# Beginning the first expert blocks' transfers inside the first route

## The chip, the cores and the metric

One core of a Trainium2 chip runs the whole program. The metric is the device time of one execution in microseconds (us). The engines are TensorE (PE), VectorE (DVE), ScalarE (ACT), GpSimd (POOL) and SyncE (SP), each with an instruction stream of its own; they meet through semaphores. SP and ACT issue plain DMAs, POOL issues the indirect ones (gathers and scatters of rows).

## The reference

3125 tokens of 256 numbers go through four layers, each added to its input: graph sums with a node MLP, a mixture of 16 experts, graph sums over the 32 largest features, and a mixture of 8 experts. The change touches the first mixture of experts and the routing that both mixtures share:

```
logits = x @ gate_w + gate_b                    # 3125 x 16
vals, idx = top_k(logits, 2); w = softmax(vals)
h = relu(x @ w1[e] + b1[e])                     # 256 -> 512
y = h @ w2[e] + b2[e]                           # 512 -> 256
out = layernorm(x + sum_k w[k] * y[idx[k]])
```

Only the two chosen experts of each token are needed, so the kernel sorts token-expert pairs into blocks of 128 that share one expert.

## The kernel before

The kernel is a sequence of stages, each a block of five engine programs: set-up, graph sums O0 with the node MLP, route r0, experts e0, sparse products m0, graph sums O1, route r1, experts e1. After each stage end_step (L219) clears the stage's semaphores, and a barrier of all engines stands between stages (L223; the end of a block, seen in the trace under the line that opens its ExitStack, L1601 for the routes and L1812 for the experts, has one more, before which each engine executes a DRAIN).

*route* (L1595) turns the top-2 lists into a token list. DVE marks each token's experts (hot), a scan and three PE products with ones count them (ps_total, ps_at), and a chain of small DVE operations rounds the counts up to blocks (cnt, end, start: L1745 to L1749). With the rows' places known, five iterations follow (L1760): DVE builds two one-hot tiles (in_block L1764, in_place L1768, in a ring of three), ACT scales one of them (named L1693), PE multiplies them (L1670) into ps_token, which holds for each block its 128 tokens. After the loop DVE computes block_expert, the expert of each block, in four operations (L1771 to L1775), waits for PE, and writes the token list (L1777, one PE transpose, L1785). POOL only makes constants at the start. SP has no program in r0; in r1 it loads all weights of e1 (`beside`).

*experts* (L1805) runs 64 blocks in e0, four buffers deep (BLOCKS = 4). For block b: SP reads the block's expert from block_expert and loads its weights W1 and W2, 512 KB each (L1864, L1867); in the first round also the bias rows of all experts into NR, 2 MB (L1869). ACT copies the block's token column into idx (L1977), POOL gathers the 128 rows (L1890). PE turns the rows (L604), ACT copies them (L1983), PE does the first layer (L1935), ACT the activation (L1991), PE the second layer (L1949), DVE adds the bias (L2031), SP stores. PE's order is: turn of block b+1, first layer of b, second layer of b-1. A buffer's next weights wait for the products of the block four before (mm1, mm2). In its first round POOL issues four gathers and then sets sumT to zero for a later stage (L1893). e1 keeps all weights on chip and has its own paths; its use of experts is not changed beyond names.

Of the kernel before, what the change touches and what calls it, by code (L numbers as in the profile page):

```python
# [7 lines left out]
P = 128  # L8
F32 = mybir.dt.float32
# [6 lines left out]
ds = bass.ds  # L16
# [20 lines left out]
def build(nc, a, out):  # L37
# [163 lines left out]
    with ExitStack() as ctx:  # L201
# [1393 lines left out]
        def route(tag, E, NB, logits=None, beside=None):  # L1595
# [5 lines left out]
            with ExitStack() as c:  # L1601
                hot = sb(tag + "hot", [P, 2, T, E], F32, c)
# [9 lines left out]
                tmp = sb(tag + "tmp", [P, 2, T, E], F32, c)  # L1612
# [6 lines left out]
                in_block = sb(tag + "in_block", [P, 3, TU, 2, NB], F32, c)  # L1619
                in_place = sb(tag + "in_place", [P, 3, TU, 2, P], F32, c)  # L1620
                named = sb(tag + "named", [P, 3, TU, 2, NB], F32, c)
                iota_bk = sb(tag + "iota_bk", [P, NB], F32, c)
                blk_ge = sb(tag + "blk_ge", [1, NB, E], F32, c)
                blk_f = sb(tag + "blk_f", [1, NB], F32, c)
# [10 lines left out]
                RING = 3  # L1635
# [7 lines left out]
                if beside:  # L1643
                    @block.sync
                    def _(sp):
                        beside(sp)
# [50 lines left out]
                def _(dve):  # L1697
# [51 lines left out]
                    link(nc.vector.tensor_tensor(start[:], end[:], cnt[:], ALU.subtract))  # L1749
# [21 lines left out]
                    link(nc.vector.tensor_scalar(blk_f[:], iota_bk[0:1, :], float(P), None, ALU.mult))  # L1771
                    link(nc.vector.tensor_tensor(blk_ge[:], blk_f[:].unsqueeze(2).to_broadcast([1, NB, E]),
                                                 end[0:1, :].unsqueeze(1).to_broadcast([1, NB, E]), ALU.is_ge))
                    link(nc.vector.tensor_reduce(blk_f[:], blk_ge[:], AX_X, ALU.add))
                    nc.vector.tensor_scalar(block_expert[:, 0:NB], blk_f[:], float(E - 1), None, ALU.min)  # L1775
# [3 lines left out]
                    if of_probs:  # L1779
                        nc.vector.tensor_scalar(unused[:], ps_c[:, 0:NB], 0.5, float(NO_ROW), ALU.is_lt, ALU.mult)  # L1780
                        link(nc.vector.tensor_scalar(place[:], ps_c[:, 0:NB], 1.0, 0.0, ALU.subtract, ALU.max))
                        nc.vector.tensor_scalar(token[:, 0:NB], place[:], 1, None, ALU.arith_shift_right)
                        nc.vector.tensor_tensor(dest[:], place[:], unused[:], ALU.add)
                    else:
                        nc.vector.tensor_scalar(token[:, 0:NB], ps_c[:, 0:NB], 1.0, 0.0, ALU.subtract, ALU.max)  # L1785
# [19 lines left out]
        def experts(tag, E, F, NB, w1, b1_cols, w2, b2, func, on_chip=None, b2_home=None, shift=None, ending=None):  # L1805
# [6 lines left out]
            with ExitStack() as c:  # L1812
                xs = sb(tag + "xs", [P, BU, D], F32, c)
                xT = sb(tag + "xT", [P, BU, K2, P], F32, c)
                W1 = sb(tag + "W1", [P, BU, K2, F], F32, c)
                W2 = sb(tag + "W2", [P, BU, FJ, D], F32, c) if not on_chip else None
# [3 lines left out]
                b2_rows = b2_home or sb(tag + "b2_rows", [P, E, D], F32, c)  # L1820
# [3 lines left out]
                rows_in = [held_sem(f"{tag}rows_in{s}") for s in range(BU)]  # L1824
                w1_in = [sem(f"{tag}w1_in{s}") for s in range(BU)]
                w2_in = [sem(f"{tag}w2_in{s}") for s in range(BU)]
                stored = [(held_sem if on_chip else sem)(f"{tag}stored{s}") for s in range(BU)]
                w1_copied = sem(tag + "w1_copied")
                b2_in, idx_ready, turned, xT_ready, mm1, hid_ready, mm2, y_ready = (sem(tag + n) for n in (
                    "b2_in", "idx_ready", "turned", "xT_ready", "first_done", "hidden_ready", "second_done", "y_ready"))  # L1830
# [22 lines left out]
                def _(sp):  # L1853
# [4 lines left out]
                    def body(i, first):  # L1858
                        for s in range(BU):
                            b = i * BU + s  # L1860
                            e = expert_of(sp, b)
                            if not first:
                                sp.wait_ge(mm1, b + 1 - BU)
                            sp.dma_start(W1[:, s, :, :], w1[ds(e, 1), :, :].rearrange("a (k p) f -> p (a k) f", p=P)).then_inc(w1_in[s], 16)  # L1864
                            if not first:
                                sp.wait_ge(mm2, b + 1 - BU)
                            sp.dma_start(W2[:, s, :, :], w2[ds(e, 1), :, :].rearrange("a (j p) d -> p (a j) d", p=P)).then_inc(w2_in[s], 16)  # L1867
                            if first and s == 0:
                                sp.dma_start(b2_rows[:, 0:E, :], b2.rearrange("(a e) d -> a e d", a=1).to_broadcast([P, E, D])).then_inc(b2_in, 16)  # L1869
                            if not first:  # L1870
                                store(b - BU, s)
# [14 lines left out]
                def _(pool):  # L1886
                    def body(i, first):
                        for s in range(BU):
                            hold(pool, "pool", idx_ready, i * BU + s + 1)
# [82 lines left out]
                def _(act):  # L1972
                    def index(b, s, first):

                        if not first:
                            act.wait_ge(turned, b + 1 - BU)
                        nc.scalar.activation(idx[:, s:s + 1], token[:, ds(b, 1)], ACT.Copy).then_inc(idx_ready, 1)  # L1977
# [17 lines left out]
                    def body(i, first, final=False):  # L1995
                        for s in range(BU):
# [3 lines left out]
                            if not (final or on_chip):  # L2000
                                index(b + BU, s, False)
                            hidden(b, s, first)

                    if not on_chip:
                        for s in range(BU):
                            index(s, s, True)
# [399 lines left out]
        route("r0", E0, NB0)  # L2406
        end_step()
        experts("e0", E0, F0, NB0, a["L0_ffn_w1"], b1_cols0, a["L0_ffn_w2"], a["L0_ffn_b2"], ACT.Relu, b2_home=NR, shift=FFN_B)
        end_step()
# [5 lines left out]
        with ExitStack() as c_later:  # L2415
# [10 lines left out]
            route("r1", E1, NB1, logit1, beside)  # L2426
# [22 lines left out]
```

## Time and profile before

| | before |
|---|---|
| median of 3 runs | 1465.14 us (1461.52 to 1465.9) |
| span of the profiled execution | 1461.7 us (the page gives no time around it) |
| PE busy | 1127.2 us, 77% |
| DVE, ACT, POOL busy | 805.1, 406.9, 744.1 us |
| first route r0 | about 493.4 to 520.9 us of the span |
| experts e0 | about 521.7 to 778 us |

The span runs from the first to the last instruction. Times of instructions are counted from its start. A mean granted clock of 1.00 is TensorE's full 2.4 GHz, 0.50 its lower level. Names such as POOLq mean the engine's instruction queue; a DRAIN is an instruction there and does not count as busy time. The rows of a gather land some us after its instruction on POOL ends.

### The profile page before, as it was taken

Reading aid. Unit: us, or ns where it says so; the run is one execution under the profiler, and the core shown is the slowest. Engines: PE = TensorE matmul, PEld = TensorE weight load, DVE = VectorE, ACT = ScalarE, POOL = GpSimd, SP = SyncE. Lnnn points to the kernel's source line nnn. Section 1 sums busy time; section 2 is a strip of 40 time slices with the busy share of each in tenths; the row PEclk is TensorE's granted clock in tenths of the full one; section 3 lists DMA queues with packets and bytes.
Section 4 is the critical chain, followed back from the end, with each engine's and each line's share of the span. In section 5 each row is a group of like instructions: output and inputs, shape, how many; then the busy total and the mean of one; then the engine's idle time right before and its main releaser. Section 6 shows DMA issues by size and latency. Waiting matters only on the chain. (4 is left out here: it accounts for less than half of the span.)

```text
span 1461.7 us, 27478 instructions
## 1 busy us (share of the span) xinstructions
PE 1127.2 (77%) x7229; PEld 963.8 (66%) x7230; DVE 805.1 (55%) x2677; ACT 406.9 (28%) x1281; POOL 744.1 (51%) x819
## 2 busy tenths in 40 slices
PE   1479988998997469999993766748888897488880
PEld 0478888887886269999992333327767786477660
DVE  7476888888656621111114889837776334733335
ACT  3201212222223224444443444340000011344330
POOL 6677777777400042222225555347667772077770
PEclk9998999999998589999996899955589895689995
DMA  5655555555300069999992222143333342333337
GB/s 181 168 152 137 139 142 148 145 142 142 100 10 15 11 236 351 349 353 353 348 346 92 80 79 79 50 154 107 101 97 109 115 116 74 120 120 97 96 97 267
DMA packets 186763, 219.96 MB, mean 150 GB/s; under 512 B 69103, under 2 KB 148503, under 8 KB 186382
## 3 DMA queue, kind: packets, MB, share of 16 engines
q1 hardware_dynamic: 148240, 125.81, 26.8%
q0 software_dynamic: 32352, 87.30, 20.5%
q10 hardware_dynamic: 6046, 5.40, 1.2%
q8 instruction: 52, 0.85, 0.2%
q14 instruction: 73, 0.60, 0.1%
HBM read 187.33 MB, written 32.19 MB: 150 GB/s over the span
## 5 line engine op out<-in xcount | busy, mean ns | idle before, releaser
L773 POOL DMA_INDIRECT O0G<-n_rows,src_tab x260 | 266.8, 1026 | 90.0 <-issue 86.9
L773 POOL DMA_INDIRECT O1G<-sparse_rows,src_tab x188 | 180.4, 960 | 106.5 <-issue 89.8
L1890 POOL DMA_INDIRECT e0xs<-token_rows,e0idx x64 | 60.5, 945 | 194.5 <-ACT e0idx L1977 192.5
L792 PE MATMUL O0ps_sums<-O0OH,O0G 128*128 128x80 f32 x1040 | 138.9, 291 | 16.9 <-DMA O0G<-n_rows,src_tab 15.9
L2031 DVE TENSOR_TENSOR e0ys<-e0ps_y,NR 128x256 f32<-128x256 f32 x64 | 27.2, 425 | 221.1 <-PE e0ps_y L1949 221.1
L792 PEld LDWEIGHTS O0ps_sums<-O0OH,O0G 128*128 128x128 f32 x1040 | 131.5, 205 | 23.1 <-issue 19.4
L792 PEld LDWEIGHTS O1ps_sums<-O1OH,O1G 128*128 128x128 f32 x752 | 118.4, 244 | 19.6 <-issue 17.2
L792 PE MATMUL O1ps_sums<-O1OH,O1G 128*128 128x80 f32 x752 | 119.0, 328 | 15.3 <-DMA O1G<-sparse_rows,src_tab 8.8
L1935 PE MATMUL e0ps_h<-e0xT,e0W 128*128 128x128 f32 x1024 | 127.2, 279 | 1.8 <-DMA e0W<-in_L_ffn_w 1.8
L1935 PEld LDWEIGHTS e0ps_h<-e0xT,e0W 128*128 128x128 f32 x1024 | 121.8, 195 | 2.1 <-DMA e0W<-in_L_ffn_w 2.1
L1949 PE MATMUL e0ps_y<-e0W,e0hidT 128*128 128x256 f32 x512 | 121.4, 381 | 0.0
L1949 PEld LDWEIGHTS e0ps_y<-e0W,e0hidT 128*128 128x128 f32 x512 | 93.1, 192 | 10.0
L1991 ACT ACTIVATE e0hidT<-e0ps_h,b_cols 128x128 f32<-128x128 f32 x256 | 73.0, 368 | 94.0 <-PE e0ps_h L1935 94.0
L2196 PE MATMUL m0ps_d<-m0w_dense,m0nT 128*128 128x512 f32 x100 | 59.4, 724 | 46.2 <-ACT m0nT L2163 46.2
L1898 POOL DMA_INDIRECT e1xs<-token_rows,token x56 | 54.5, 973 | 51.0 <-POOLq L223 34.2
L2076 POOL DMA_INDIRECT m0Y<-expert_out,m0gidx x50 | 50.7, 1015 | 56.7 <-ACT m0gidx L2070 46.9
L1446 PE MATMUL O0ps<-O0hT,w_mlp 128*128 128x128 f32 x400 | 60.4, 299 | 10.8 <-ACT O0hT L1421 10.8
L1903 POOL DMA_INDIRECT placed_rows<-e1ys,dest x56 | 57.6, 1029 | 18.6 <-issue 14.0
L880 DVE TENSOR_TENSOR adj<-adj,O0ps_adj 128x200 f32 x132 | 48.0, 364 | 34.5 <-issue 16.8
L2296 ACT ACTIVATE O1nT<-O1ps_n 128x256 f32<-128x256 f32 x25 | 9.6, 383 | 203.2 <-PE O1ps_n L604 203.2
L1407 ACT ACTIVATE O0yT<-O0ps,b_mlp 128x128 f32<-128x128 f32 x100 | 31.1, 362 | 122.7 <-PE O0ps L1446 118.8
L979 PE MATMUL O1ps_part<-O1adj_more,NR 128*128 128x304 f32 x200 | 63.9, 473 | 0.0
(371 smaller groups left out, 2396.9 us busy)
## 6 DMA issues: line engine op xcount, KB each, us to landing
e0W<-in_L_ffn_w SPq DMA_DIRECT2D x128, 512.0 KB, 5.9
O0EA<-in_edge_attr SPq DMA_DIRECT2D x97, 128.0 KB, 2.9
expert_out<-e0ys SPq DMA_DIRECT2D x64, 128.0 KB, 5.4
O0G<-n_rows,src_tab POOLq DMA_INDIRECT x260
e1W_all<-in_L_ffn_w SPq DMA_DIRECT2D x16, 256.0 KB, 5.6
n_rows<-NR SPq DMA_DIRECT2D x5, 640.0 KB
token_rows<-O0N SPq DMA_DIRECT2D x25, 128.0 KB, 2.5
m0own<-token_rows SPq DMA_DIRECT2D x25, 128.0 KB, 2.7
```

The lines of the kernel that those rows point to most:

```text
L773: pool.indirect_dma_start(out=self.G[:, s, k, :], out_offset=None, in_=self.rows_dram, in_offset=bass.IndirectOffsetOnAxis(ap=src_tab[:, g ...
L792: last = nc.tensor.matmul(self.ps[o % 2][0:rows.shape[1], half * P:half * P + WINDOW], rows, self.OH[:, h, k, 0:WINDOW], start=(k == 0), s ...
L979: last = nc.tensor.matmul(self.ps_part[:, 0:MORE_W], NR[:, t, half * P:(half + 1) * P], self.adj[:, c, t, 0:MORE_W], start=(t == 0), stop= ...
L1446: last = nc.tensor.matmul(ps_l[:, m * P:(m + 1) * P], w_mlp[:, l, k, m * P:(m + 1) * P], hT[:, s, k, :], start=(k == 0), stop=(k == K2 - 1))
L1890: pool.indirect_dma_start(out=xs[:, s, :], out_offset=None, in_=token_dram, in_offset=bass.IndirectOffsetOnAxis(ap=idx[:, s:s + 1], axis=0 ...
L1898: pool.indirect_dma_start(out=xs[:, b % BU, :], out_offset=None, in_=token_dram, in_offset=bass.IndirectOffsetOnAxis(ap=token[:, b:b + 1], ...
L1903: pool.indirect_dma_start(out=placed_dram, out_offset=bass.IndirectOffsetOnAxis(ap=dest[:, b:b + 1], axis=0), in_=ys[:, b % BU, :], in_off ...
L1935: last = nc.tensor.matmul(ps_h[:, s % 2, j * P:(j + 1) * P], W1[:, s, k, j * P:(j + 1) * P], xT[:, s, k, :], start=(k == 0), stop=(k == K2 ...
L1949: last = nc.tensor.matmul(ps_y[:, s % 2, 0:D], hidT[:, s, j, :], rows, start=(j == 0), stop=(j == FJ - 1))
L1991: last = nc.scalar.activation(hidT[:, s, j, :], ps_h[:, s % 2, j * P:(j + 1) * P], func, bias=b1_cols[:, ds(e * FJ + j, 1)])
L2076: pool.indirect_dma_start(out=self.Y[:, s, k, :], out_offset=None, in_=ys_dram, in_offset=bass.IndirectOffsetOnAxis(ap=self.idx[:, s, k:k ...
L2196: nc.tensor.matmul(ps_d[:], nT[:, s, k, :], w_dense[:, k, :], start=(k == 0), stop=False)
```

## The change

A class FirstBlocks owns the row, weight and semaphore objects of e0's first four blocks, and lives from before r0 to after e0. In r0 SP gets a program: it issues the bias rows at once, waits for block_expert, and issues the eight weight loads of blocks 0 to 3. POOL, after its constants, waits for the token list and issues the four gathers. e0 leaves these out in its first round; its POOL begins with the clearing of sumT, and ACT no longer copies the first four index columns. In both routes block_expert is found early: DVE turns the row of block ends into a column (multiply with the identity, reduce), compares each block's start with each end on 16 (8) partitions, PE sums over partitions with ones, and DVE writes block_expert inside the first of the five iterations. The four old operations go. The route's larger scratch tiles (hot, tmp, in_block, in_place, named) are placed in sumT, which is free there.

```diff
+        class FirstBlocks:
+            def load(self, sp, expert_ready):
+                sp.dma_start(self.b2_rows[:, 0:self.E, :], ...).then_inc(self.b2_in, 16)
+                sp.wait_ge(expert_ready, 1)
+                for s in range(BLOCKS):
+                    e = sp.value_load(block_expert[0:1, s:s + 1], min_val=0, max_val=self.E - 1)
+                    self.load_block(sp, s, e)          # W1 and W2 of buffer s
+            def fetch(self, pool):
+                for s in range(BLOCKS):
+                    pool.indirect_dma_start(out=self.xs[:, s, :], out_offset=None, in_=token_dram,
+                                            in_offset=bass.IndirectOffsetOnAxis(ap=token[:, s:s + 1], axis=0)).then_inc(self.rows_in[s], 16)
@@ route, sync
+                        if ahead:
+                            ahead.load(sp, s_expert)
@@ route, gpsimd, after the constants
+                    if ahead:
+                        pool.wait_ge(s_out, 1)
+                        ahead.fetch(pool)
@@ route, tensor, after ps_at
+                    pe.wait_ge(s_past, 1)
+                    nc.tensor.matmul(ps_t[0:1, P:P + NB], ones[0:E, 0:1], past_end[:], start=True, stop=True).then_inc(s_before, 1)
@@ route, vector
-                    link(nc.vector.tensor_tensor(start[:], end[:], cnt[:], ALU.subtract))
+                    nc.vector.tensor_tensor(start[:], end[:], cnt[:], ALU.subtract)
+                    link(nc.vector.tensor_tensor(end_diag[:], end[0:E, :], ident[0:E, 0:E], ALU.mult))
+                    link(nc.vector.tensor_reduce(end_col[:], end_diag[:], AX_X, ALU.add))
+                    nc.vector.tensor_scalar(past_end[:], iota_bk[0:E, :], float(P), end_col[:, 0:1], ALU.mult, ALU.is_ge).then_inc(s_past, 1)
@@ in the loop over the five iterations
-                    (the four operations of L1771 to L1775 behind the loop)
+                        if i == 0:
+                            dve.wait_ge(s_before, 1)
+                            nc.vector.tensor_scalar(block_expert[:, 0:NB], ps_t[0:1, P:P + NB], float(E - 1), None, ALU.min).then_inc(s_expert, 1)
@@ the token list
+                        nc.vector.tensor_scalar(token[:, 0:NB], ...).then_inc(s_out, 1)
@@ experts, sync and gpsimd, first round
+                            if first:
+                                continue
@@ experts, scalar
-                        for s in range(BU):
-                            index(s, s, True)
```

## Rows read from the trace of the kernel before

**Rows 1.** Windows of 20 us: busy time and (instructions) of each engine, granted clock, DMA share, GB/s
```profile
520.00:540.00 20.00, 7.51 (x38) 6.74 (x39) 0.51 (x2) 2.84 (x13) 14.14 (x7) 0.69 0.83 289
...
560.00:580.00 20.00, 20.00 (x139) 18.53 (x138) 2.12 (x5) 8.96 (x34) 4.79 (x6) 1.00 1.04 357
```
**Rows 2.** Waits, 520 to 810 us: who waited for whom, us, times, longest
```profile
PE e0ps_x L604 <- DMA e0xs<-token_rows,e0idx: 10.3, 2, 7.4
...
PE e0ps_h L1935 <- DMA e0W<-in_L_ffn_w: 1.8, 1, 1.8
```
**Rows 3.** Timeline, two blocks in the middle of e0
```profile
639.80 1.95 PE L1935 MATMUL e0ps_h<-e0xT,e0W 128*128 128x128 f32 x16
...
643.53 1.95 PE L1935 MATMUL e0ps_h<-e0xT,e0W 128*128 128x128 f32 x16
```
**Rows 4.** Timeline, end of r0, start of e0: start, length, instruction, [idle before <- releaser]
```profile
505.50 1.48 DVE L1768 TENSOR_TENSOR r0in_place<-iota_w,r0part 128x1280 f32<-128x1280 f32 x1
...
507.24 12.74 PE L1670 MATMUL r0ps_token<-r0in_place,r0named 128*64 128x128 f32 x100 [6.06 <-ACT r0named L1693]
...
520.66 0.23 DVE L1785 TENSOR_SCALAR token<-r0ps_turned 128x64 int32<-128x64 f32 x1 [0.37 <-PE r0ps_turned L1674]
521.66 0.48 ACT L1977 ACTIVATE e0idx<-token 128x1 int32<-128x1 int32 x4 [5.86 <-PEq L223]
...
522.72 0.98 POOL L1890 DMA_INDIRECT e0xs<-token_rows,e0idx  x1 [28.16 <-ACT e0idx L1977]
...
524.00 0.95 POOL L1890 DMA_INDIRECT e0xs<-token_rows,e0idx  x1 [0.30 <-issue]
...
526.50 0.94 POOL L1890 DMA_INDIRECT e0xs<-token_rows,e0idx  x1 [0.30 <-issue]
...
527.43 8.44 POOL L1893 MEMSET sumT<- 128x9984 f32 x1
...
527.99 0.69 PE L604 MATMUL e0ps_x<-ident,e0xs 128*128 128x128 f32 x2 [7.37 <-DMA e0xs<-token_rows,e0idx]
...
531.62 0.69 PE L604 MATMUL e0ps_x<-ident,e0xs 128*128 128x128 f32 x2 [2.94 <-DMA e0xs<-token_rows,e0idx]
...
532.10 3.07 PE L1935 MATMUL e0ps_h<-e0xT,e0W 128*128 128x128 f32 x16
...
542.71 1.95 PE L1935 MATMUL e0ps_h<-e0xT,e0W 128*128 128x128 f32 x16
```
**Rows 5.** Timeline, DVE at the place of the new operations, in r0 and in r1
```profile
501.29 0.57 DVE L1751 TENSOR_TENSOR r0at<-r0ps_at,r0start 128x400 f32<-128x400 f32 x1 [1.90 <-PE r0ps_at L1664]
...
1256.58 0.37 DVE L1751 TENSOR_TENSOR r1at<-r1ps_at,r1start 128x200 f32<-128x200 f32 x1 [0.49 <-PE r1ps_at L1664]
```
**Rows 6.** Line L1601, end of r0: operation xcount, ns min/median/max, first and last start
```profile
L1601 POOLq DRAIN  x1: 524/524/524, 494.1 to 494.1; - x1
...
L1601 DVEq DRAIN  x1: 240/240/240, 520.7 to 520.7; - x1
```
**Rows 7.** POOL's DRAIN at three stage ends, its last indirect DMA (timeline), and SP's load
```profile
387.84 0.95 POOL L773 DMA_INDIRECT O0G<-n_rows,src_tab  x1 [0.30 <-issue]
...
L1214 POOLq DRAIN  x1: 21087/21087/21087, 373.2 to 373.2; - x1
...
757.03 0.94 POOL L1890 DMA_INDIRECT e0xs<-token_rows,e0idx  x1 [2.79 <-ACT e0idx L1977]
...
L1812 POOLq DRAIN  x1: 8730/8730/8730, 757.0 to 757.0; - x1
...
1425.75 0.98 POOL L1903 DMA_INDIRECT placed_rows<-e1ys,dest  x1 [0.30 <-issue]
...
L1812 POOLq DRAIN  x1: 11872/11872/11872, 1424.1 to 1424.1; - x1
...
1427.90 0.37 SPq L2381 DMA_DIRECT2D NR<-placed_rows  x1
```
**Rows 8.** DMA issues, 1240 to 1290 us: operation, count, median us to landing
```profile
e1xs<-token_rows,token POOLq DMA_INDIRECT x9, 3.3
```

More of the change, by code:

```diff
@@ L1592, in finish, with route @@
                 nc.vector.reciprocal(deg_inv[:], deg_inv[:])
-        def route(tag, E, NB, logits=None, beside=None):
+        def route(tag, E, NB, logits=None, beside=None, ahead=None):
             with ExitStack() as c:
-                hot = sb(tag + "hot", [P, 2, T, E], F32, c)
                 both = sb(tag + "both", [P, E, T + 1], F32, c)
@@ L1618, in route, with in_sums @@
                 part = sb(tag + "part", [P, 2, T, 2], F32, c)
-                in_block = sb(tag + "in_block", [P, 3, TU, 2, NB], F32, c)
-                in_place = sb(tag + "in_place", [P, 3, TU, 2, P], F32, c)
-                named = sb(tag + "named", [P, 3, TU, 2, NB], F32, c)
+                RING = 3
+                free_rows, taken = sumT[:].rearrange("p h w -> p (h w)"), [0]
+                def in_sums(*sizes):
+                    first = taken[0]
+                    taken[0] += int(np.prod(sizes))
+                    assert taken[0] <= 3 * WIN
+                    names = "abcd"[:len(sizes)]
+                    return free_rows[:, first:taken[0]].rearrange(f"p ({' '.join(names)}) -> p {' '.join(names)}", **dict(zip(names, sizes)))
+                in_block, named = in_sums(RING, TU, 2, NB), in_sums(RING, TU, 2, NB)
+                in_place = in_sums(RING, TU, 2, P)
+                hot, tmp = in_sums(2, T, E), in_sums(2, T, E)
                 iota_bk = sb(tag + "iota_bk", [P, NB], F32, c)
-                blk_ge = sb(tag + "blk_ge", [1, NB, E], F32, c)
-                blk_f = sb(tag + "blk_f", [1, NB], F32, c)
+                end_diag = sb(tag + "end_diag", [E, E], F32, c)
+                end_col = sb(tag + "end_col", [E, 1], F32, c)
+                past_end = sb(tag + "past_end", [E, NB], F32, c)
                 ii = sb(tag + "ii", [P, NB], I32, c)
@@ L1641, in route @@
                 TE = T * E
-                if beside:
+                if beside or ahead:
                     @block.sync
                     def _(sp):
-                        beside(sp)
+                        if beside:
+                            beside(sp)
+                        if ahead:
+                            ahead.load(sp, s_expert)
                 @block.gpsimd
@@ L1803, in wait, with __init__, load_block, experts @@
                 eng.wait_ge(self.loaded, 32 * self.E)
-        def experts(tag, E, F, NB, w1, b1_cols, w2, b2, func, on_chip=None, b2_home=None, shift=None, ending=None):
+        class FirstBlocks:
+            def __init__(self, tag, c, E, F, w1, w2, b2, b2_rows):
+                self.E, self.w1, self.w2, self.b2, self.b2_rows = E, w1, w2, b2, b2_rows
+                self.xs = sb(tag + "xs", [P, BLOCKS, D], F32, c)
+                self.W1 = sb(tag + "W1", [P, BLOCKS, K2, F], F32, c)
+                self.W2 = sb(tag + "W2", [P, BLOCKS, F // P, D], F32, c)
+                self.rows_in = [held_sem(f"{tag}rows_in{s}") for s in range(BLOCKS)]
+                self.w1_in = [held_sem(f"{tag}w1_in{s}") for s in range(BLOCKS)]
+                self.w2_in = [held_sem(f"{tag}w2_in{s}") for s in range(BLOCKS)]
+                self.b2_in = held_sem(tag + "b2_in")
+            def load_block(self, sp, s, e):
+                sp.dma_start(self.W1[:, s, :, :], self.w1[ds(e, 1), :, :].rearrange("a (k p) f -> p (a k) f", p=P)).then_inc(self.w1_in[s], 16)
+                sp.dma_start(self.W2[:, s, :, :], self.w2[ds(e, 1), :, :].rearrange("a (j p) d -> p (a j) d", p=P)).then_inc(self.w2_in[s], 16)
+            def load(self, sp, expert_ready):
+                sp.dma_start(self.b2_rows[:, 0:self.E, :], self.b2.rearrange("(a e) d -> a e d", a=1).to_broadcast([P, self.E, D])).then_inc(self.b2_in, 16)
+                sp.wait_ge(expert_ready, 1)
[6 more added lines that the diff above has]
+                                            in_offset=bass.IndirectOffsetOnAxis(ap=token[:, s:s + 1], axis=0)).then_inc(self.rows_in[s], 16)
+        def experts(tag, E, F, NB, w1, b1_cols, w2, b2, func, on_chip=None, ahead=None, shift=None, ending=None):
             BU = BLOCKS_LATE if on_chip else BLOCKS
@@ L1812, in experts @@
             with ExitStack() as c:
-                xs = sb(tag + "xs", [P, BU, D], F32, c)
+                xs = ahead.xs if ahead else sb(tag + "xs", [P, BU, D], F32, c)
                 xT = sb(tag + "xT", [P, BU, K2, P], F32, c)
-                W1 = sb(tag + "W1", [P, BU, K2, F], F32, c)
-                W2 = sb(tag + "W2", [P, BU, FJ, D], F32, c) if not on_chip else None
+                W1 = ahead.W1 if ahead else sb(tag + "W1", [P, BU, K2, F], F32, c)
+                W2 = ahead.W2 if ahead else None
                 hidT = sb(tag + "hidT", [P, BU, FJ, P], F32, c)
@@ L1819, in experts @@
                 idx = None if on_chip else sb(tag + "idx", [P, BU], I32, c)
-                b2_rows = b2_home or sb(tag + "b2_rows", [P, E, D], F32, c)
+                b2_rows = ahead.b2_rows if ahead else sb(tag + "b2_rows", [P, E, D], F32, c)
                 ps_x = pb(tag + "ps_x", [P, 2, 512], c)
@@ L1972, in _, with index @@
                 def _(act):
-                    def index(b, s, first):
-                        if not first:
-                            act.wait_ge(turned, b + 1 - BU)
+                    def index(b, s):
+                        act.wait_ge(turned, b + 1 - BU)
                         nc.scalar.activation(idx[:, s:s + 1], token[:, ds(b, 1)], ACT.Copy).then_inc(idx_ready, 1)
@@ L2000, in body @@
                             if not (final or on_chip):
-                                index(b + BU, s, False)
+                                index(b + BU, s)
                             hidden(b, s, first)
-                    if not on_chip:
-                        for s in range(BU):
-                            index(s, s, True)
                     xT_copy(0, 0, True)
@@ L2405, in build @@
         end_step()
[L2406 to L2409, printed above, removed]
+        with ExitStack() as c_first:
+            first_blocks = FirstBlocks("e0", c_first, E0, F0, a["L0_ffn_w1"], a["L0_ffn_w2"], a["L0_ffn_b2"], NR)
+            route("r0", E0, NB0, ahead=first_blocks)
+            end_step()
+            experts("e0", E0, F0, NB0, a["L0_ffn_w1"], b1_cols0, a["L0_ffn_w2"], a["L0_ffn_b2"], ACT.Relu, ahead=first_blocks, shift=FFN_B)
+            end_step()
         sparse_products()
@@ L2424, in beside @@
                 sp.wait_ge(pads_in, 32)
-            route("r1", E1, NB1, logit1, beside)
+            route("r1", E1, NB1, logit1, beside=beside)
             end_step()
```

35 lines of the change are left out of this document (13 added, 22 removed).

## Prediction

> **What bounds the kernel now.** Read the whole-core page first, then the stretch that the change touches: the first route ("r0") and the first expert stage ("e0", 64 blocks). In windows of 20 us e0 runs with PE busy for the full 20 us at granted clock 1.00 and 357 GB/s of DMA once it is under way [rows 1]. DMA looks full too, so the list of waits decides: in the whole stage PE waits 10.3 us for gathered rows and 1.8 us for weights, nothing else for a DMA [rows 2]. Those waits lie at the start. In steady state the first layer of one block starts 3.73 us after that of the block before (639.80, 643.53) [rows 3], and PE has no gap. So e0 ends as late as its first undisturbed block starts, plus a fixed number of periods. That block is block 2: its first layer starts at 542.71 [rows 4]. I write every gain as a shift of that point, since all that follows (57 more blocks, then three stages) stands behind PE's chain and moves with it.
>
> How the point comes about [rows 4]: the token list is ready at 520.66 + 0.23 = 520.89; an all-engine barrier ends the route and ACT runs again at 521.66; POOL starts the first gather at 522.72; PE turns block 0 at 527.99. Ahead of block 0's first layer PE's program has the turn of block 1, whose rows (issued at 524.00) let it go only at 531.62; the first layer follows at 532.10, at a low clock (mean granted clock of the window 0.69 [rows 1]). Block 1 then waits for its weights, and block 2 starts at 542.71. From first turn to block 2: 14.72 us.
>
> **The change, part by part.**
>
> *Bias rows and weights, moved ahead.* SP gets 2 MB of bias at the route's start, and 8 weight loads of 512 KB once the experts of the blocks are known. That is when DVE has done the first in_place (505.50 + 1.48 = 506.98 [rows 4]) plus one 0.2 us instruction. 4.2 MB at the 357 GB/s of [rows 1] take 11.8 us, so with 2 us for SP's register loads all lands near 521, while PE and DVE are busy with the one-hot products until 507.24 + 12.74 = 519.98 [rows 4]. The loads use no engine but SP, whose queue holds nothing else in the route. I cost them at nothing; the cover is the 13 us between 507 and 520, and if it were gone, block 1 would wait for weights as it does now. What it removes: that 1.8 us wait, the low clock after it, and the DMA load that made the second gather late.
>
> *Finding the expert early.* Three small DVE instructions (about 0.2 us each, 0.6 us) go ahead of L1751, where DVE stands idle 1.90 us for PE [rows 5]; hidden. One PE product and one DVE instruction of 0.2 us follow; PE has nothing to do until 507.24, and the first iteration's products, at the low clock, take longer than DVE's two operations. The four old instructions at the end of DVE's loop lay beside PE's products (PE ends 519.98). Sum 0. The second route gets these too; its DVE idles 0.49 us at the same place [rows 5], so at worst 0.1 us is lost. The scratch moved into sumT changes no shape: 0.
>
> *First four gathers, moved into the route.* This is the part that I distrust. Before, POOL issues them behind the barrier, from 522.72 to 526.50 + 0.94, one every 1.26 us [rows 4], and nobody waits for POOL. Now POOL waits for the token list, issues four gathers, and only then meets the barrier that all five engines wait at. Start: 520.89 plus the 0.8 us that POOL now takes from ACT's index (about 521.9) to its gather at 522.72 [rows 4], so 521.7; the last starts at 525.5 and ends at 526.4. At each end of a block of engine programs every engine executes a DRAIN. DVE's ends with its last instruction (240 ns from 520.7), POOL's with its small route work took 524 ns [rows 6]. But where indirect DMAs stand before it, POOL's DRAIN goes on long after the last one: ends at 394.3 against a last gather that ends at 388.8 (5.5 us), at 765.8 against 758.0 (7.8 us), at 1436.0 against 1426.7 (9.2 us); these are the shortest, the middle and the longest of five such places [rows 7]. Before, these tails lie where POOL has nothing to do and other engines end the stage much later. Now the tail stands on the path. No row shows a barrier that really waited for it, so the bounds are 0 and 9.2 us; I take 7.8, the middle row, which is also a gather of the same tile. DRAIN ends at 526.4 + 7.8 = 534.2; from DVE's DRAIN end (520.94) to ACT's first instruction is 0.72 us, so the engines start e0 at 534.9, where they started at 521.66.
>
> The Trainium skill speaks against my tail: "Perfetto Trace Analysis", DMA Instruction — SWDGE, says that the profiler's end of such a DMA is the end of descriptor generation and that data moves after it, and "DMA: Bandwidth & Descriptors", Anatomy of one DMA, gives about 2.0 us of fixed cost for that. As an estimate from that page a DRAIN would end at 528.4, block 2 would start at 537.8 and the sum would be about -4.4 us; this is near the first rival below, which is priced from rows. The trace does not agree: SP issues the load that waits for the last scatters at 1427.90 [rows 7], and the DRAIN behind those scatters runs 8 us longer.
>
> *The start of e0 afterwards.* Rows and weights of four blocks are there, so PE turns block 0 at 534.9 and no DMA holds blocks 0 to 3. Two turns of 0.69 us each, ACT's copy of the first beside the second; first layer of block 0 at +1.45. It takes 3.07 as before at the low clock: +4.5. Turn 0.4, block 1 at about +4.95; block 2 one period later, +8.7 (8.2 if the clock rises sooner, 10.5 if it falls back as before). That replaces 14.72: the waits saved are worth 6.0 us. Block 2 starts at 534.9 + 8.7 = 543.6 against 542.71: +0.9 us.
>
> *What is late next.* POOL in e0 now begins with the memset of sumT (8.44 us [rows 4]), then the gather of block 4 at +8.6. Before, four gathers stood ahead of it and still block 4's rows had about 10 us. PE wants to turn block 4 just ahead of block 3's first layer, +8.7 + 3.73 - 0.2 = +12.2. A lightly loaded gather lands 3.3 us after issue [rows 8]: +11.9, no wait. Under load block 0's took 5.3 (522.72 to 527.99): a wait of 1.7. By then two 512 KB loads and a store are in flight; I take 0.5, nearer the light row.
>
> Sum: 0 (early expert) + 0.9 (drain tail 7.8 and barrier against waits saved) + 0.5 (block 4) = +1.4 us. On the profiled execution's 1461.7 us of span that is 1463.1; the runs' median, 1465.14, lies 3.4 above that span (the page gives nothing of what surrounds it, and the lowest run, 1461.52, is about the span), so I add the sum to the median: 1466.5 us. A measurement of this kernel tells about 0.3%, 4.4 us, from no change, so this is "no change": some 14 us of earlier transfers, taken back by a barrier that waits for POOL.
>
> **Rivals.**
>
> 1. *The barrier does not wait for a tail, only for the rows to land.* For it: no row shows a barrier held by the tail. Against: the five DRAIN rows. Last gather issued 525.5, landed 3.3 us later at 528.8, engines start at 529.5, block 2 at 538.2: -4.5 us; with no wait at all (527.1), -6.9. With 0.5 for block 4, -4.0 to -6.4; I take 1459.9. The two pages of the Trainium skill that point this way are named above.
>
> 2. *POOL's order makes it slower.* One mechanism, at POOL: the tail is the longest row's 9.2, and behind it come the memset and then block 4's gather, on a DMA that is loaded again. Block 2 at 526.4 + 9.2 + 0.7 + 8.7 = 545.0, +2.3 us; the gather lands 5.3 to 7.6 after issue (e0's second gather needed 7.6, 524.00 to 531.62 [rows 4]), so PE waits 1.7 to 4.0: +4.0 to +6.3, about 1470.3 us. It decides from a landing of about 3.6 us on. For it: POOL's program order. Against: only one block's weights are under way then, where before there were four and the bias.
>
> 3. *The weights are not early.* If SP's program starts late (expert known after 515, say) the loads collide with the gathers, and the waits of [rows 2] other than the first (10.3 - 7.4 + 1.8 = 4.7 us) come back behind the drain: +5 to +6, also near 1470. Against it: every input of the expert is there by 502, and SP is idle.
>
> **How the numbers follow.** Forecast 0.62, rival 1 0.20, rival 2 0.14, rival 3 0.04. The likeliest one's own range follows from tails of 5.5 to 9.2: 1464 to 1468. Rival 1 brings the low end to 1459, rival 2 the high end to 1470; what is outside is the no-tail end and the worst of rivals 2 and 3. Rival 1 straddles the 4.4 us, most of it beyond once its no-wait end counts: faster 0.16. Of rivals 2 and 3 most is beyond: slower 0.15. The rest, 0.69, is within 0.3%.
>
> **What would show it.** In the changed trace: POOL's DRAIN at the end of the first route ending 5 to 9 us after the fourth gather, and PE's first turn of e0 only after it (near 535), with weight loads between 508 and 521; then no PE wait on weights, and block 2's first layer within 2 us of 542.7 in that trace's own time from the route's start. PE's first turn before 530 proves the tail wrong; a PE wait of over 1.5 us on rows at block 4 means rival 2; weight loads starting after 515 mean rival 3. The prediction is wrong if block 2 starts more than 4 us from where it started.

## The result, and the profile after

The changed kernel takes 1458.9 us (median of 20 runs), the kernel before 1462.64 us (20 runs). The ratio is 0.9973 with a 95% interval of 0.9961 to 0.9985: 3.9 us faster, between 2.2 and 5.7. The forecast was no change. The trace comes close to the first rival, which priced a barrier that waits only until the rows have landed at -4.0 to -6.4 us.

The profiled execution of the changed kernel spans 1459.9 us, against 1461.7. The two spans can't be subtracted for the change: the stage in front of the route, which nothing touches, ended 5.85 us later in this execution (the first route's first instruction on POOL starts at 499.29, against 493.44 in the profile of before). So I count from that start, and to the first layer of block 3, which stands behind the turn of block 4 and so holds any wait for block 4's rows. Block 3 of e0 starts at 548.49 in the view below, 49.20 us after the route's start; before, it started at 546.44 in that profile's time, 53.00 us after. That is -3.8 us. The two lines of before:

```profile
493.44 0.19 POOL L1650 IOTA r0ii<- 128x64 int32 x1 [104.65 <-SPq L1601]
546.44 1.95 PE L1935 MATMUL e0ps_h<-e0xT,e0W 128*128 128x128 f32 x16
```

The timeline of the changed kernel, end of r0 and start of e0 (start, length, instruction, idle before and releaser), which answers to [rows 4]. Here and below the lines between those shown are left out:

```profile
499.29 0.20 POOL L1662 IOTA r0ii<- 128x64 int32 x1 [107.58 <-POOLq L223]
507.07 0.57 DVE L1771 TENSOR_TENSOR r0at<-r0ps_at,r0start 128x400 f32<-128x400 f32 x1 [1.28 <-PE r0ps_at L1679]
512.67 0.20 DVE L1792 TENSOR_SCALAR block_expert<-r0ps_total 1x64 int32<-1x64 f32 x1
513.01 13.31 PE L1687 MATMUL r0ps_token<-sumT 128*64 128x128 f32 x100 [5.69 <-ACT sumT L1710]
513.87 0.42 SPq L1837 DMA_DIRECT2D e0W<-in_L_ffn_w  x1
520.38 0.41 SPq L1838 DMA_DIRECT2D e0W<-in_L_ffn_w  x1
527.01 0.23 DVE L1803 TENSOR_SCALAR token<-r0ps_turned 128x64 int32<-128x64 f32 x1 [0.37 <-PE r0ps_turned L1691]
527.51 0.98 POOL L1849 DMA_INDIRECT e0xs<-token_rows,token  x1 [27.10 <-DVE token L1803]
531.30 0.95 POOL L1849 DMA_INDIRECT e0xs<-token_rows,token  x1 [0.30 <-issue]
535.42 8.42 POOL L1939 MEMSET sumT<- 128x9984 f32 x1 [3.18 <-POOLq L223]
535.46 1.09 PE L604 MATMUL e0ps_x<-ident,e0xs 128*128 128x128 f32 x4 [8.48 <-PEq L223]
536.68 3.75 PE L1981 MATMUL e0ps_h<-e0xT,e0W 128*128 128x128 f32 x16
540.65 2.31 PE L1981 MATMUL e0ps_h<-e0xT,e0W 128*128 128x128 f32 x16
544.00 0.95 POOL L1936 DMA_INDIRECT e0xs<-token_rows,e0idx  x1 [0.15 <-issue]
544.75 1.95 PE L1981 MATMUL e0ps_h<-e0xT,e0W 128*128 128x128 f32 x16
548.27 0.38 PE L604 MATMUL e0ps_x<-ident,e0xs 128*128 128x128 f32 x2
548.49 1.95 PE L1981 MATMUL e0ps_h<-e0xT,e0W 128*128 128x128 f32 x16
```

Line L1601 of it, 500 to 540 us (ns min/median/max, first and last start), which answers to [rows 6]:

```profile
L1601 DVEq DRAIN  x1: 258/258/258, 527.0 to 527.0; - x1
L1601 POOLq DRAIN  x1: 7357/7357/7357, 527.3 to 527.3; - x1
```

POOL's DRAIN begins at 527.3 and lasts 7.36 us, but most of that is the four gathers. It ends at 534.66; the last gather ends at 531.30 + 0.95 = 532.25. The tail is 2.4 us, not 7.8. In the trace's DMA records the last packet of POOL's own queue ends at 534.12, so for 1.9 us of the tail the rows are still moving and 0.5 us lie behind their landing. All engines wait for it: PE's first turn is released by the barrier at 535.46 and not by a DMA, and PE waits for no rows and no weights in all of e0, where it waited 10.3 and 1.8 us [rows 2].

Two windows of the changed kernel that answer to [rows 1]. The first holds 5.85 us more of the route than its counterpart of before, so its busy times can't be compared; PE is idle for 9 us of it, 8.5 of them ahead of the first turn. In the second the stage runs as before.

```profile
520.00:540.00 20.00, 11.01 (x78) 10.29 (x77) 1.94 (x4) 2.43 (x8) 8.40 (x5) 0.78 0.51 169
560.00:580.00 20.00, 20.00 (x144) 18.72 (x143) 2.42 (x6) 8.47 (x32) 4.89 (x6) 1.00 1.03 355
```

### The profile page after: what moved, and what is told of

It is laid out like the page before. It is cut to its first block and busy times, and to the rows that moved or that the text cites. A ratio compares the mean times of both kernels' runs of the same rounds, so it can differ in the third digit from the quotient of the medians.

```text
span 1459.9 us, 27461 instructions
## 1 busy us (share of the span) xinstructions
PE 1126.5 (77%) x7233; PEld 963.0 (66%) x7234; DVE 805.2 (55%) x2677; ACT 407.0 (28%) x1277; POOL 748.6 (51%) x819
## 5 line engine op out<-in xcount | busy, mean ns | idle before, releaser
L1936 POOL DMA_INDIRECT e0xs<-token_rows,e0idx x60 | 57.0, 950 | 159.2 <-ACT e0idx L2022 158.4
L2238 PE MATMUL m0ps_d<-m0w_dense,m0nT 128*128 128x512 f32 x100 | 62.4, 758 | 46.4 <-ACT m0nT L2205 46.4
L1446 PEld LDWEIGHTS O0ps<-O0hT,w_mlp 128*128 128x128 f32 x400 | 56.3, 217 | 12.9 <-ACT O0hT L1421 12.2
```

The source lines that it names most:

```text
L1446: last = nc.tensor.matmul(ps_l[:, m * P:(m + 1) * P], w_mlp[:, l, k, m * P:(m + 1) * P], hT[:, s, k, :], start=(k == 0), stop=(k == K2 - 1))
L1936: pool.indirect_dma_start(out=xs[:, s, :], out_offset=None, in_=token_dram, in_offset=bass.IndirectOffsetOnAxis(ap=idx[:, s:s + 1], axis=0 ...
L2238: nc.tensor.matmul(ps_d[:], nT[:, s, k, :], w_dense[:, k, :], start=(k == 0), stop=False)
```

## The experiments

This table gathers the stretch from all profiles but that of the last gather experiment (fifty-two gathers), in us; each number is a difference of two times in a timeline ("start": POOL's first instruction of the first route; "list": the end of DVE's token instruction; "first turn": PE's first instruction of e0; "r1": length of the second route's one-hot products).

| kernel | start to list | list to first turn | list to block 3 | start to block 3 | r1 |
|---|---|---|---|---|---|
| before | 27.45 | 7.10 | 25.55 | 53.00 | 14.07 |
| before, again | 28.81 | 6.91 | 24.58 | 53.39 | 14.05 |
| changed | 27.95 | 8.22 | 21.25 | 49.20 | 12.58 |
| changed, again | 27.61 | 8.26 | 21.34 | 48.95 | 12.60 |
| gathers behind the barrier | 27.51 | 4.36 | 19.68 | 47.19 | 12.62 |
| twelve gathers | 27.13 | 18.14 | 31.51 | 58.64 | 12.60 |
| loads collide | 27.95 | 12.09 | 25.36 | 53.31 | 12.55 |
| weights late | 27.98 | 8.24 | 32.71 | 60.69 | 12.59 |
| memset late as well | 27.39 | 4.38 | 17.55 | 44.94 | 12.59 |
| old second route | 27.24 | 8.26 | 22.28 | 49.52 | 12.58 |
| early expert alone | 27.19 | 7.18 | 25.87 | 53.06 | 14.00 |
| scratch alone | 27.51 | 6.89 | 26.01 | 53.52 | 12.43 |

The diffs show the lines that carry a change; "..." and the end of a diff stand for lines left out, such as declarations and the waits of extra semaphores.

**The four gathers behind the barrier again,** still straight from the token list:

```diff
-                    if ahead:
-                        pool.wait_ge(s_out, 1)
-                        ahead.fetch(pool)
...
+                        if first:
+                            ahead.fetch(pool)
```

> The changed kernel, but the first four gathers are issued at the start of e0, behind the barrier, straight from the token list; bias rows and weights stay early. Theory A (the early weights pay, the early gathers cost, because the barrier waits for POOL's DRAIN): the engines start e0 0.8 us after the token list instead of 8.2, the rows of block 0 land some 4.5 us after the token list, block 2's first layer starts 3 to 4 us earlier than in the changed kernel, counted from the token list (17.5 there), and the time is 7 to 8 us under before (ratio 0.995). Theory B (the early gathers themselves pay): about 4 us under before at best, or no gain at all (ratio 0.997 to 1.000).

It took 1455.45 us (9 runs) beside 1462.5 for the kernel before (14 runs): ratio 0.9953 (0.9932 to 0.9975). Its timeline:

```profile
522.16 0.98 POOL L1846 DMA_INDIRECT e0xs<-token_rows,token  x1 [27.89 <-POOLq L223]
525.02 0.69 PE L604 MATMUL e0ps_x<-ident,e0xs 128*128 128x128 f32 x2 [4.61 <-DMA e0xs<-token_rows,token]
526.89 8.44 POOL L1938 MEMSET sumT<- 128x9984 f32 x1
535.49 1.14 POOL L1935 DMA_INDIRECT e0xs<-token_rows,e0idx  x1 [0.16 <-ACT e0idx L2021]
540.07 0.44 PE L604 MATMUL e0ps_x<-ident,e0xs 128*128 128x128 f32 x2 [1.77 <-DMA e0xs<-token_rows,e0idx]
```

PE turns block 0 4.36 us after the list instead of 8.22, and block 2 starts 13.96 us after it (17.51 in the changed kernel). Then block 4's rows are late: the memset holds POOL until 535.33, the gather is issued at 535.49, and PE waits 1.77 us. This is the mechanism of rival 2, in an experiment and at a small price. So moving the gathers into the route cost the changed kernel some 2 us at block 3 (49.20 against 47.19).

**Twelve gathers in the route** (eight more, into a tile that is free then), which splits a tail that grows with the number of gathers from one that does not:

```diff
+                for s in range(8):
+                    pool.indirect_dma_start(out=NR[:, 16 + s, :], out_offset=None, in_=token_dram,
+                                            in_offset=bass.IndirectOffsetOnAxis(ap=token[:, 4 + s:5 + s], axis=0)).then_inc(self.extra, 16)
```

> The changed kernel with eight more gathers of 128 rows behind the four in the route, into rows of NR that nothing uses then. Theory L (POOL's DRAIN ends when the last rows have landed): DRAIN ends 2 to 3 us after the last gather's instruction, as with four (2.4), and e0 starts 10 us later (8 x 1.25). Theory N (the tail grows with the gathers that stand before the DRAIN, which is why the long stages showed 5 to 9 us): the tail is 4 us or more, and e0 starts 12 us later or more.

One run took 1467.6 us beside 1462.5. The timeline and line L1601:

```profile
533.85 0.94 POOL L1853 DMA_INDIRECT NR<-token_rows,token  x1 [0.30 <-issue]
537.92 1.09 PE L604 MATMUL e0ps_x<-ident,e0xs 128*128 128x128 f32 x4 [18.40 <-PEq L223]
```
```profile
L1601 POOLq DRAIN  x1: 17257/17257/17257, 519.8 to 519.8; - x1
```

The DRAIN ends at 537.06, 2.3 us after the last gather (534.79). The tail does not grow from 4 to 12; the start of e0 moves by the 10 us of the eight gathers. Its two parts do move: the last packet ends at 536.26, so the rows move for 1.5 us of the tail and 0.8 us lie behind the landing (1.9 and 0.5 with four gathers).

**The weight loads issued with the gathers:**

```diff
-                            ahead.load(sp, s_expert)
+                            ahead.load(sp, s_out)
```

> The changed kernel, but SP's eight weight loads wait for the token list, so that they are in flight beside the four gathers. Theory L (DRAIN waits for landing): the rows land 5 to 8 us after issue, the tail grows from 2.4 to 4 us or more, and block 0's first turn comes later than in the changed kernel. Theory N (number of gathers): the tail stays near 2.4. Either way the weights hold PE again and the time is 4 us or more above the changed kernel.

One run took 1462.35 us beside 1462.5. The timeline and line L1601:

```profile
525.29 0.42 SPq L1837 DMA_DIRECT2D e0W<-in_L_ffn_w  x1
528.36 0.95 POOL L1849 DMA_INDIRECT e0xs<-token_rows,token  x1 [0.31 <-issue]
536.39 1.09 PE L604 MATMUL e0ps_x<-ident,e0xs 128*128 128x128 f32 x4 [12.35 <-PEq L223]
```
```profile
L1601 POOLq DRAIN  x1: 11229/11229/11229, 524.4 to 524.4; - x1
```

With weights in flight the DRAIN ends at 535.63, 6.3 us after the last gather (529.31). The last packet of the gathers ends at 535.06, 5.7 us after the last gather, and the DRAIN ends 0.6 us behind it. So the tail of four gathers follows the landing of their rows: 2.4 us when no other transfer is under way, 6.3 beside 4 MB of loads, and it takes back the whole gain (block 3 at 53.31). PE does not wait for weights here, which had been expected; the loss is the tail.

**The weights not early:** SP loads them and the bias rows at the start of e0.

```diff
-                            ahead.load(sp, s_expert)
+                            sp.wait_ge(s_expert, 1)
...
+                                e = expert_of(sp, b)
+                                ahead.load_block(sp, s, e)
...
```

> The changed kernel, but bias rows and the eight weight loads are issued at the start of e0, as before the change; the four gathers stay in the route. If the weights are what pays, block 2's first layer starts 21 us or more after the token list (before 21.8, changed 17.5) and the time is no better than before, or 1 to 5 us worse. If the gathers pay, it stays near 18.

One run took 1467.13 us beside 1462.5. PE's timeline:

```profile
535.38 3.79 PE L1985 MATMUL e0ps_h<-e0xT,e0W 128*128 128x128 f32 x16 [3.50 <-DMA e0W<-in_L_ffn_w]
545.19 3.78 PE L1985 MATMUL e0ps_h<-e0xT,e0W 128*128 128x128 f32 x16 [5.60 <-DMA e0W<-in_L_ffn_w]
555.27 1.95 PE L1985 MATMUL e0ps_h<-e0xT,e0W 128*128 128x128 f32 x16
```

The first turn comes as in the changed kernel (8.24 us after the list), but PE waits 3.5 and 5.6 us for weights and block 3 is 11.5 us later. The early weights carry the gain; early gathers without them lose.

**Gathers behind the barrier and the memset behind the whole stage** (on top of the first edit above):

```diff
-                        if first:
-                            nc.gpsimd.memset(sumT[:], 0.0)
...
+                        nc.gpsimd.memset(sumT[:], 0.0)
```

> Early weights, the four gathers behind the barrier, and sumT cleared by POOL after its last gather of e0 instead of after the first four. With the gathers behind the barrier PE waited 1.8 us for block 4's rows, because the gather stood behind the 8.4 us memset. If that is the memset's doing (the mechanism of my second rival, which the changed kernel did not show), the wait goes and the time falls by 1.8 us more, to about 9 us under before (ratio 0.994). If block 4's rows are late for another reason (the load of the DMA), the wait stays and the time is that of the version with the memset in its old place (0.995).

1452.99 us (12 runs) beside 1460.37 (17): ratio 0.9957 (0.9939 to 0.9975). Its timeline:

```profile
526.30 0.69 PE L604 MATMUL e0ps_x<-ident,e0xs 128*128 128x128 f32 x2 [4.63 <-DMA e0xs<-token_rows,token]
529.59 0.95 POOL L1935 DMA_INDIRECT e0xs<-token_rows,e0idx  x1 [1.43 <-ACT e0idx L2020]
539.26 0.38 PE L604 MATMUL e0ps_x<-ident,e0xs 128*128 128x128 f32 x2
539.47 1.95 PE L1979 MATMUL e0ps_h<-e0xT,e0W 128*128 128x128 f32 x16
```

Block 4's gather is issued 9.7 us before PE turns it, the wait is gone, and block 3 starts 2.1 us sooner after the list than with the memset in front. The times do not separate the two (0.9953 and 0.9957). Both lie below the changed kernel's ratio, with intervals that overlap it.

**Fifty-two gathers,** to see whether a long history makes the 5 to 9 us of [rows 7]:

```diff
+                for r in range(6):
+                    if r:
+                        pool.wait_ge(self.extra, 128 * r)
+                    for s in range(8):
+                        pool.indirect_dma_start(out=NR[:, 16 + s, :], ...).then_inc(self.extra, 16)
```

> The changed kernel with 48 more gathers in the route behind the four, in six rounds of eight, each round after the rows of the one before have landed. Theory L (POOL's DRAIN ends when the last rows have landed): DRAIN ends 2 to 3 us after the last gather's instruction, as with 4 (2.4) and 12 (2.3); the 5 to 9 us of the long stages then have another reason. Theory N (a long series of gathers leaves POOL work that DRAIN waits for): 5 us or more. The time itself is some 75 to 80 us longer and says nothing.

One run took 1529.71 us (the extra gathers are on the path). The timeline and line L1601:

```profile
587.32 0.94 POOL L1856 DMA_INDIRECT NR<-token_rows,token  x1 [2.02 <-DMA NR<-token_rows,token]
596.07 0.95 POOL L1856 DMA_INDIRECT NR<-token_rows,token  x1 [0.30 <-issue]
```
```profile
L1601 POOLq DRAIN  x1: 14227/14227/14227, 587.1 to 587.1; - x1
```

The DRAIN ends at 601.33, 4.3 us after the last gather. That is between the two expectations. The rows do not take longer: between the rounds POOL waits 2.0 us for them (first line), and the last packet ends at 598.44, 1.4 us after the last gather. For the 2.8 us from 598.5 to 601.3 the DMA view of this run shows nothing:

```profile
DMA packets 0, 0.00 MB, mean 0 GB/s; under 512 B 0, under 2 KB 0, under 8 KB 0
```

So this DRAIN goes on for 2.9 us after the rows have landed, where it was 0.5 us with four gathers and 0.8 with twelve: the part behind the landing grows with the number of gathers. These two parts also make up the 7.7 us at the end of e0 in the kernel before, the middle row of [rows 7]: the last packet of its gathers ends at 762.55, 4.6 us after the last of its 64 gathers and beside weight loads, and the DRAIN ends 3.1 us later. At the other four stage ends of that profile the part behind the last packet is 3.0, 7.2, 5.1 and 8.4 us after 260, 50, 188 and 112 indirect DMAs of other kinds, so the count alone does not give it.

**The second route.** The changed kernel's second route was shorter too, by 1.5 us in its one-hot products, where I had costed it at 0 or a loss of 0.1. Three edits and two repeats look for the cause. The kernel before, with no edit:

> The kernel before, profiled a second time, to see which lengths repeat. In the first profile the second route's one-hot products took 14.07 us, in the changed kernel and five experiments 12.55 to 12.62. If the change shortens the second route, 14.07 comes again within 0.1 us; if the length hangs on the moment at which the granted clock rises by chance, anything from 12.5 to 14.1 may come. The first route's products: 12.74 again, or up to 13.4 by the same chance.

```profile
1262.38 14.05 PE L1670 MATMUL r1ps_token<-r1in_place,r1named 128*56 128x128 f32 x100 [5.79 <-ACT r1named L1691]
507.94 14.10 PE L1670 MATMUL r0ps_token<-r0in_place,r0named 128*64 128x128 f32 x100 [6.06 <-ACT r0named L1693]
```

14.05 comes again (one run 1463.41 us, beside 1461.46). The first route's 12.74 does not: 14.10 this time, so that route's length varies by 1.4 us between executions of one kernel. The changed kernel with the old way to find the experts in the second route only:

```diff
-                    pe.wait_ge(s_past, 1)
-                    nc.tensor.matmul(ps_t[0:1, P:P + NB], ones[0:E, 0:1], past_end[:], start=True, stop=True).then_inc(s_before, 1)
+                    if ahead:
+                        pe.wait_ge(s_past, 1)
+                        nc.tensor.matmul(ps_t[0:1, P:P + NB], ones[0:E, 0:1], past_end[:], start=True, stop=True).then_inc(s_before, 1)
...
+                    if not ahead:
+                        link(nc.vector.tensor_scalar(blk_f[:], iota_bk[0:1, :], float(P), None, ALU.mult))
```

> The changed kernel, but the second route finds its experts at the end of the DVE loop as before; the first route keeps everything. If the early expert is what shortens the second route's products, they go back from 12.6 to about 14.1 us, and the token list comes 22.4 us after the first total product instead of 20.8. If it is the scratch moved into sumT, or chance, they stay at 12.6 and 20.8.

One run took 1455.9 us beside 1461.46. The timeline:

```profile
1255.89 12.58 PE L1690 MATMUL r1ps_token<-sumT 128*56 128x128 f32 x100 [5.79 <-ACT sumT L1711]
535.24 0.95 POOL L1948 DMA_INDIRECT e0xs<-token_rows,e0idx  x1 [0.15 <-issue]
540.45 0.44 PE L604 MATMUL e0ps_x<-ident,e0xs 128*128 128x128 f32 x2 [1.15 <-DMA e0xs<-token_rows,e0idx]
```

12.58: it is not the early expert. This execution, whose first route and e0 are the changed kernel's, also has a wait of 1.15 us for block 4's rows. The clock was up at block 1 (1.95 us, where the changed kernel's took 2.31), but that brought PE only 0.2 us sooner to the turn: 4.06 us after the gather's issue, against 4.27 in the changed kernel, where the rows had landed by then. Most of the wait is that the rows came later, 5.21 us after issue; why is not shown. Now the early expert alone, on the kernel before:

```diff
+                    pe.wait_ge(s_past, 1)
+                    nc.tensor.matmul(ps_t[0:1, P:P + NB], ones[0:E, 0:1], past_end[:], start=True, stop=True).then_inc(s_before, 1)
...
+                        if i == 0:
+                            dve.wait_ge(s_before, 1)
+                            nc.vector.tensor_scalar(block_expert[:, 0:NB], ps_t[0:1, P:P + NB], float(E - 1), None, ALU.min)
```

> The kernel before with nothing but the early expert in both routes (own scratch tiles, no early loads, gathers behind the barrier). If the early expert shortens the second route: products 12.6 us, total product to turn 20.8 us, and the stage e0 starts as before (block 3 about 53.0 us after the route's start). If it is the scratch in sumT: 14.1 and 22.4 us as in the kernel before.

```profile
1262.99 14.00 PE L1674 MATMUL r1ps_token<-r1in_place,r1named 128*56 128x128 f32 x100 [5.19 <-ACT r1named L1695]
```

14.00, and block 3 at 53.06 as before: the early expert by itself gives nothing (one run 1463.95 us, beside 1461.46). And the scratch moved into sumT alone:

```diff
-                in_place = sb(tag + "in_place", [P, 3, TU, 2, P], F32, c)
+                in_block, named = in_sums(RING, TU, 2, NB), in_sums(RING, TU, 2, NB)
+                in_place = in_sums(RING, TU, 2, P)
+                hot, tmp = in_sums(2, T, E), in_sums(2, T, E)
```

> The kernel before with nothing but the routes' scratch moved into sumT. The second route's products took 14.00 to 14.07 us in three profiles with scratch of its own (one of them with the early expert), 12.55 to 12.62 in seven with the scratch in sumT (one of them without the early expert in that route). If the scratch's place decides: 12.6 us, and the rest as before (block 2 of e0 49.3 to 49.6 us after the first route's start). If it is another part of the change (early weights or gathers in e0) or chance: 14.0 us.

```profile
1267.44 12.43 PE L1677 MATMUL r1ps_token<-sumT 128*56 128x128 f32 x100 [5.80 <-ACT sumT L1698]
```

12.43: the scratch's place goes with the shorter products, in every profile (three at 14.00 to 14.07 with scratch of its own; ten at 12.43 to 12.62 with the scratch in sumT, the tenth of them the run with fifty-two gathers, which is not in the table and has 12.48). The one run, 1467.65 us beside 1464.43, says nothing of 1.5 us. The windows show what is shorter. The second 2 us of the products, before (again) and with the scratch alone:

```profile
1264.38:1266.38 2.00, 2.00 (x11) 2.00 (x10) 1.64 (x2) 2.00 (x10) 0.00 (x0) 0.50 0.00 0
```
```profile
1269.44:1271.44 2.00, 2.00 (x17) 2.00 (x16) 1.91 (x3) 2.00 (x10) 0.00 (x0) 0.82 0.00 0
```

PE is busy for the whole window in both, but the granted clock (third column from the end) is 0.50 and 0.82: 1.2 GHz throughout, against a rise to 2.4 GHz within the window. Why the clock rises about 3 us sooner there stays open. The changed kernel again, with no edit:

> The changed kernel, profiled a second time, for what repeats. Second route's products 12.6 us again if they are no chance. POOL's DRAIN ends 2.4 us after the fourth gather again; block 3 of e0 starts 49.2 to 49.5 us after the route's start (53.0 and 53.4 in two profiles of the kernel before). First route's products anywhere from 12.5 to 14.1 us, by the moment at which the clock rises; where they are short and the clock is up early, PE waits about 1 us for block 4's rows, as in the run with the old second route.

Its POOL DRAIN runs from 520.6 for 7.391 us, to 527.99, 2.4 us after the last gather (525.56); block 3 starts at 48.95, the second route's products take 12.60, and the timeline lists no wait of PE for block 4's rows, though block 3 starts 0.2 us later behind block 2 than in the changed kernel's first profile (one run 1459.22 us, beside 1464.43).

## Why the prediction was wrong

**The step that failed** is "I take 7.8, the middle row" for the tail of POOL's DRAIN. It measured 2.4 us in the changed kernel, twice: 1.9 us until the last packet of the rows and 0.5 us behind it. With that the sum of the prediction reads 0.9 - (7.8 - 2.4) = -4.5; block 2 then came 9.29 us after the first turn instead of 8.7, and block 4 cost nothing: -3.9 us. The two repeated profiles give -3.8 and -4.4 from the route's start to block 3 (49.20 - 53.00, 48.95 - 53.39). The bounds of that term (0 to 9.2) held the truth; the choice in them did not. The rows came from the ends of long stages, and the shortest of them (5.5) is already twice what four gathers leave. The middle one, which I took, has two parts that the route lacks: weight loads beside the gathers (4.6 us to the last packet) and 64 gathers ahead of the DRAIN (3.1 us behind it). I had the landing of a light gather, 3.3 us from its issue [rows 8], beside them: 0.95 us of instruction and 2.35 of flight is near the tail measured.

Of the 7.6 us between the 1466.5 forecast and the 1458.9 measured, 2.5 are the kernel before, whose median is 1462.64 and not 1465.14; the rest is the sum. The sums come out as written, but for 0.1 us (the middle row is 7.7, not 7.8); 61 blocks, not 57, follow block 2, which no term uses.

The estimate from the Trainium skill that I set aside ("DMA: Bandwidth & Descriptors", Anatomy of one DMA: about 2.0 us of fixed cost, most of it the confirmation that the last byte has landed) is near the 2.4 us measured with no other transfer under way. The runs do not bear it out beside weight loads (6.3 us) or after 52 gathers (4.3 us).

Why the part behind the landing grows with the number of gathers, and why it is 5 to 8 us at three of the long stages, stays open.

**Steps that held.** The early expert is hidden: DVE still idles 1.28 us at the same place [rows 5], and alone it changes nothing. Weights are issued from 513.87 to 520.38, 14.6 to 21.1 us after the route's start (508.0 to 514.5 in the time of the profile before), inside the forecast stretch; no PE wait on weights is left. The last gather ends 32.96 us after the route's start, in the old profile's time 526.4, as forecast. Block 4's rows, costed at 0.5 us, cost 0, about 0.2 and 1.15 us in three profiles with the same e0.

**A term that I had not seen.** "The scratch moved into sumT changes no shape: 0" missed 1.5 us in the second route. At e0 the change is worth -4.0 us (mean start to block 3 of the three profiles with the changed first route and e0, 49.22, against the four with the old e0, 53.24). With this -1.5 the traces say -5.5 us and the times -3.9 (2.2 to 5.7 faster). The sum lies inside the interval; whether 1.6 us are given back elsewhere the runs do not tell. That the measured 3.9 us equal the shift at e0 alone is then partly luck.

**The rivals.** Rival 1 described what happened (block 2 at 538.2 forecast, 544.75 - 5.85 = 538.90 measured). Rival 2's order on POOL is real, but its wait is small where it shows (0.2 to 1.8 us in six profiles), and its 9.2 us tail never came. Rival 3 is refuted by the issue times. What it described, loads beside the gathers, was run: 4.1 us at block 3 against the changed kernel, by a longer tail and not by the waits that I priced at 4.7; weights behind the barrier cost 11.5.

## What to carry to other kernels

When work with indirect DMAs is moved ahead of an all-engine barrier, price the barrier by the landing of the last DMA under the load of that moment, plus a part that grows with the number of gathers (0.5 us after 4, 2.9 after 52 here), not by the DRAINs of other stages, whose loads and counts were others. Move transfers ahead that no engine stands behind (the weights on SP paid for everything here), and leave those whose queue the barrier waits for behind it: that alone was worth about 2 us more at block 3. A cleanup that sits between the first transfers and the next ones (the memset of 8.4 us) becomes visible as soon as the start gets faster.

## What the runs showed of the hardware that was not expected

A DRAIN of POOL behind gathers ends after their rows have landed, not with the landing: 0.5 us after the last packet with 4 gathers, 0.8 with 12, 2.9 with 52. From the last gather instruction that is 2.3 to 2.4 us with no other transfer under way (4 or 12 gathers), 6.3 us with 4 MB of weights in flight (4 gathers), 4.3 us after 52 gathers; without gathers the DRAIN takes 0.52 us.

The same one-hot products, 100 instructions, took between 12.5 and 14.1 us in the first route from one execution to the next, by the moment at which the granted clock rose from 0.50 to 1.00 (about 3 us into them in the 12.74 us of the first profile of before, 6 us in the 14.10 of the second). In the second route that moment went with the place of the scratch tiles, in thirteen profiles of thirteen.
